# State-space stage with taps on VectorE and C spread from three bf16 parts; dense feed-forward with its second product turned

## The chip, the cores and the metric

The kernel runs on the 8 cores of one Trainium2 chip. Four cores work on each of the two batch elements; the first stages are computed by every core for both batches, the last ones for a core's own share of 256 tokens. The metric is the device time in microseconds of the slowest core. TensorE is PE, VectorE is DVE, ScalarE is ACT, GpSimd is POOL, and SyncE (SP) issues the DMAs.

## The reference

`x` is 2 x 1024 tokens of 128 features in fp32. Eight sublayers follow each other, each with a residual and a layer norm ahead. The change touches two of them. The first is a selective state-space layer:

```python
xz = hidden_states @ in_proj_w.T
x, z = jnp.split(xz, 2, axis=-1)                       # 256 channels each
xc = conv_general_dilated(x, conv_w, 4 taps, causal, one filter per channel) + conv_b
u = silu(xc)
dt_low, Bp, Cp = jnp.split(u @ x_proj_w.T, [8, 8 + 16], axis=-1)
dt = dt_low @ dt_proj_w.T + dt_proj_b
delta = jax.nn.softplus(dt + dt_proj_b)
A = -jnp.exp(A_log)                                    # 256 x 16
# per batch b, channel d, state n, over the tokens l:
#   state = exp(delta * A) * state + delta * B * u;   y += state * C
y = (y + u * D) * silu(z)
return y @ out_proj_w.T
```

The other is the third sublayer, two retention layers that each end with a dense feed-forward:

```python
h = jax.nn.gelu(h @ ffn_w1[i] + ffn_b1[i], approximate=False)   # 128 -> 512
X = h @ ffn_w2[i] + ffn_b2[i] + Y                               # 512 -> 128
```

## The kernel before

The kernel is a row of stages. In each stage the five engines run their own programs, ordered by semaphores only; between stages all engines meet at a barrier. PSUM has 8 banks of 128 x 512 fp32.

**The state-space stage** (`mamba_stage`, L270) works feature-major: 128 channels on the partitions, 1024 tokens of one batch along a row. There are 2 batches x 2 halves of 128 channels. Its first part, here called the lead, makes u, the gate, B, C and delta. The convolution is done by PE: VectorE multiplies the input projection's weights by each tap (L536), and PE then adds four shifted products for every block of 512 tokens (`conv`, L349: 8 blocks, 32 fp32 products, which are 64 rows in the trace). ScalarE applies silu while it takes the blocks out of PSUM (L459), `project` (L357) makes the 40 rows of B, C and dt, `time_step` (L365) widens dt to 128 channels, and `gate_block` (L373) makes z. The blocks go round all 8 banks in the order of the list `LEAD`. softplus is computed as max(z, 0) plus ln(1 + e^-|z|), or a short series where that is small: VectorE makes -|z| (L555), ScalarE the exponential, the logarithm and a square (`logs`, L472 to L477), VectorE four passes (`softplus`, L561 to L564).

The second part has 64 units, one for each batch, half and state, in that order: n is the innermost. Unit m is spread over the engines:

- SP loads row n of B from DRAM onto all 128 partitions (L333), 512 KB, into one of 3 slots. The rows were stored once per batch (L326).
- POOL multiplies it with delta times u (L524) into `inp`, which has 2 buffers.
- ScalarE writes the decay exp(delta * A) into one of two PSUM pairs (L485), once the scan two units back is over.
- VectorE scans (L574, `scan`) and multiplies the state with the spread C (L581, `read_out`).
- PE spreads C over the partitions: a one-column selection of the identity, 32 rows in fp32, times the rows of B and C (`spread`, L380), two products of 512 columns into the one PSUM pair of C, once the read product of unit m - 1 is over. Then it adds the read product of unit m - 1 into the sum bank with the identity as weights (`total`, L394), two more fp32 products.

PE's program runs spread(m) and then total(m - 1). After 16 units VectorE multiplies the sum by the gate (`gates`, L589), and at the end of a batch PE makes the output projection (L402), which VectorE adds to x (L569). Two of the four softplus stand ahead of the first unit, the others behind the read products of m = 1 and m = 3. ScalarE loads a new table whenever the function changes between silu, exponential and logarithm.

**The dense feed-forward** (stages f20 and f21) uses `moe_stage` (L1937) with one expert and no router. Its 1024 tokens are two groups of 512. For each group PE makes four products of 512 columns (L1994), ScalarE gelu (L2054), and PE then the second product by token tiles: a bias product (L2005) and 4 tiles x 4 parts with hid as weights and 128 columns each (L2009), after which VectorE adds the bank to the stream (L2093). Group 1 starts its first products behind group 0's second.

In the trace an fp32 matrix product has two rows, a bf16 product one.

## Time and profile before

| what | value |
|---|---|
| median of 3 runs | 1508.59 us (1507.21 to 1562.79) |
| the profiled execution | 1514.51 us, span of its slowest core 1512.7 us |
| spans of the 8 cores | 1492.6 to 1512.7 us, granted clock 0.804 to 0.818 |
| busy share | PE 82%, PE weight loads 42%, DVE 54%, ACT 32%, POOL 18% |
| state-space stage | 24.6 to 382.7 us of the span |
| stages f20, f21 | from 561.5 and from 660.0 us, some 23 us each |

Shares are means over stages that are bound by different engines. A row of the profile names the line of the code, the engine, what is written and read, and the count; the idle time at a row's end is what its engine waited just before, with the work that released it. The granted clock is TensorE's: 1.00 is 2.4 GHz and 0.50 is 1.2 GHz.

### The profile page before, as it was taken

To read this page: it belongs to the slowest core of one execution; us is meant where nothing else is said; L and a number is where in the kernel's file an instruction comes from. 1 tells how busy PE (TensorE), PEld (TensorE's weight loads), DVE (VectorE), ACT (ScalarE), POOL (GpSimd) and SP (SyncE) were. 2 spreads that over 40 slices of the span, in tenths; PEclk is the share of its full clock that TensorE was granted. 3 is DMA by queue.
4 is the path that set the end of the run, shared out by engine and by line. 5 is a ranking of instruction groups with operands and counts; after the bars stand their busy time and mean duration, and the time that the engine had idled before them with its cause. 6 is when DMAs were issued, how large, how long until landed. Compare 5 with 4: busy or idle time off the path is not lost. (4 is left out here: it accounts for less than half of the span.)

```text
span 1512.7 us, 15897 instructions; the slowest of 8 cores (1492.6 to 1512.7 us)
## 1 busy us (share of the span) xinstructions
PE 1233.1 (82%) x5627; PEld 628.5 (42%) x5627; DVE 823.0 (54%) x1753; ACT 485.7 (32%) x697; POOL 267.6 (18%) x188
## 2 busy tenths in 40 slices
PE   3948999999667877968758998799848998568997
PEld 2312334333435655645323443476613443322446
DVE  2278887888666632715657770422456672345304
ACT  2282222222311222123203556334312456221233
POOL 0034664654002611610200000000010000200000
PEclk9968999999658858978856999799955899755558
DMA  3123454453400000001350100000350100031000
GB/s 110 22 79 83 126 135 115 128 126 81 138 0 31 1 0 1 1 1 40 132 120 1 33 2 2 8 0 1 136 139 1 33 2 2 3 77 29 1 1 4
DMA packets 21134, 73.47 MB, mean 49 GB/s; under 512 B 4830, under 2 KB 9310, under 8 KB 18718
## 3 DMA queue, kind: packets, MB, share of 16 engines
q1 hardware_dynamic: 21054, 72.45, 17.6%
q8 instruction: 45, 0.74, 0.2%
q14 instruction: 35, 0.29, 0.1%
HBM read 67.58 MB, written 4.39 MB: 48 GB/s over the span
## 5 line engine op out<-in xcount | busy, mean ns | idle before, releaser
L1299 DVE TENSOR_REDUCE small<-psum 128x1 f32<-128x512 f32 (+3 forms) x384 | 194.1, 551 | 100.8 <-PE psum L1187 67.2
L380 PE MATMUL psum<-scratch,constants 32*128 32x512 f32 x256 | 132.1, 636 | 26.5 <-DVE products L581 26.5
L574 DVE TENSOR_TENSOR_SCAN scratch<-psum,scratch 128x1024 f32<-128x1024 f32 x64 | 146.1, 2282 | 0.0
L524 POOL TENSOR_TENSOR scratch<-scratch,normed 128x1024 f32<-128x1024 f32 x43 | 103.4, 2405 | 171.2 <-DVE scratch L599 91.3
L485 ACT ACTIVATE psum<-weights,small 128x1024 f32<-128x1024 f32 x64 | 71.5, 1118 | 191.0 <-DVE scratch L574 191.0
L394 PE MATMUL psum<-products,constants 128*128 128x512 f32 x256 | 131.3, 637 | 0.0
L2009 PEld LDWEIGHTS psum<-weights,scratch 128*128 128x128 f32 x960 | 119.7, 200 | 23.6 <-issue 17.2
L2009 PE MATMUL psum<-weights,scratch 128*128 128x128 f32 x960 | 124.4, 286 | 1.6 <-DVE expert_weights L1930 0.5
L1187 PE MATMUL psum<-weights 72*128 72x512 bf16 (+3 forms) x192 | 70.7, 427 | 50.2 <-DMA weights<-q_parts 45.4
L2097 DVE SCALAR_TENSOR_TENSOR x_stream<-psum,expert_weights,x_stream 128x128 f32<-128x128 f32 x192 | 54.0, 344 | 98.8 <-PE psum L2009 87.2
L2054 ACT ACTIVATE scratch<-psum,weights 128x512 f32<-128x512 f32 x96 | 66.0, 687 | 107.9 <-PE psum L1994 107.9
L581 DVE TENSOR_TENSOR products<-scratch,psum 128x1024 f32<-128x1024 f32 x64 | 78.1, 1220 | 32.3 <-PE psum L380 27.3
L1245 ACT ACTIVATE scratch<-psum 128x1024 f32<-128x1024 f32 (+1 forms) x64 | 56.1, 916 | 118.9 <-PE psum L1169 118.9
L380 PEld LDWEIGHTS psum<-scratch,constants 32*128 32x128 f32 x256 | 44.0, 190 | 109.0 <-DVE products L581 69.2
L1994 PE MATMUL psum<-scratch,weights 128*128 128x512 f32 (+1 forms) x192 | 77.1, 550 | 3.9 <-ACTq L2040 2.2
L394 PEld LDWEIGHTS psum<-products,constants 128*128 128x128 f32 x256 | 45.0, 195 | 82.5 <-issue 82.2
L1187 PE MATMUL psum<-scratch 72*128 72x512 bf16 (+3 forms) x192 | 69.4, 396 | 4.1 <-DVE scratch L1279 2.1
L1994 PE MATMUL psum<-normed_t,weights 128*128 128x512 f32 x96 | 63.1, 787 | 6.6 <-ACTq L2040 6.6
L1190 PE MATMUL psum<-constants_bf 128*128 128x128 bf16 x256 | 64.3, 254 | 0.0
L1167 PE MATMUL psum<-weights 75*128 75x512 bf16 (+3 forms) x192 | 55.3, 371 | 9.7 <-issue 3.5
L1187 PEld LDWEIGHTS psum<-weights 72*128 72x128 bf16 x192 | 20.6, 111 | 92.7 <-DMA weights<-q_parts 45.8
L1534 DVE TENSOR_REDUCE small<-psum 128x1 f32<-128x512 f32 x48 | 32.2, 689 | 47.9 <-PE psum L1461 24.8
(357 smaller groups left out, 1941.8 us busy)
## 6 DMA issues: line engine op xcount, KB each, us to landing
normed<-b_rows SPq DMA_DIRECT2D x43, 512.0 KB, 4.7
normed_again<-b_rows SPq DMA_DIRECT2D x21, 512.0 KB, 4.6
weights<-in_retention SPq DMA_DIRECT2D x1, 5068.5 KB, 19.1
weights<-in_gated_layer SPq DMA_DIRECT2D x1, 5036.5 KB, 15.9
weights<-k_parts SPq DMA_DIRECT2D x24, 192.0 KB
weights<-in_wide_experts SPq DMA_DIRECT2D x1, 4193.0 KB, 12.8
k_parts<-scratch SPq DMA_DIRECT2D x18, 128.0 KB, 2.4
weights<-q_parts SPq DMA_DIRECT2D x12, 192.0 KB
```

The costliest lines, as they stand in the source:

```text
L380: ins = nc.tensor.matmul(c.bank(C_BANK + g), c.ident[0:BC, NSTATE + n:NSTATE + n + 1].to_broadcast([BC, P]), proj[b][0:BC, g * GRP:(g + 1) ...
L394: ins = nc.tensor.matmul(c.bank(SUM_BANK + g), c.ident, read[:, m % 2, g * GRP:(g + 1) * GRP], start=False, stop=m % NSTATE == NSTATE - 1)
L485: nc.scalar.activation(decay[m % 2], delta[b][:, k, :], ACT.Exp, scale=neg_a[:, k, n:n + 1]).then_inc(s_dec, 1)
L524: nc.gpsimd.tensor_tensor(inp[:, m % 2, :], du[b][:, k, :], b_slots[m % B_SLOTS], ALU.mult).then_inc(s_inp, 1)
L574: nc.vector.tensor_tensor_scan(state[:, m % 2, :], decay[m % 2], inp[:, m % 2, :], 0.0, ALU.mult, ALU.add).then_inc(s_st, 1)
L581: nc.vector.tensor_tensor(read[:, m % 2, :], state[:, m % 2, :], c_all, ALU.mult).then_inc(s_rd, 1)
L1187: ins = nc.tensor.matmul(bank[:, 0:hi - lo], q_buf[r][0:PROD_ROWS, h * SEQ + i * P:h * SEQ + n], k_buf[r][0:PROD_ROWS, h * SEQ + lo:h * SE ...
L1190: ins = nc.tensor.matmul(bank[:, hi - lo - P:hi - lo], c.ident_bf, mask, start=False, stop=True, skip_group_check=True)
L1299: nc.vector.tensor_reduce(dst, bank[:, 0:hi - lo], AX.X, ALU.max, negate=True).then_inc(s_max, 1)
L1994: nc.tensor.matmul(bank_of((e * nf + q) % 4), w1(e, f), src, start=True, stop=True).then_inc(s_h, 1)
L2009: ins = nc.tensor.matmul(bank[:, t * P:(t + 1) * P], hid[:, slot(g, e), f, t * P:(t + 1) * P], w2(e, f), start=(f == 0 and not own), stop= ...
L2054: nc.scalar.activation(hid[:, slot(g, e), f, :], bank_of((e * nf + q) % 4), func, bias=b1(e, f)).then_inc(s_ra, 1)
```

## The change

In the state-space stage:

- PE no longer convolves. It makes the plain input projection (`raw`, two products of 512 columns for each half and batch), ScalarE takes it out of PSUM with the last tap as scale and the bias (`first_tap`), and VectorE adds the other three taps in place, each a pass over 1023, 1022 or 1021 columns that reads the PSUM pair shifted (`other_taps`). Silu is then a pass of ScalarE from SBUF. `conv_w` is loaded as 8 columns instead of 1024. Evacuations are of whole pairs (1024 columns).
- B and C are split for each batch into a bf16 high, middle and low part, stacked on 96 partitions (`high_part`, `rest_part`, `middle_part`, `low_part`), and `spread` selects from them with bf16 weights (`part_rows`): one bf16 product where there was an fp32 one.
- inp and state have 3 buffers, row slots are 4; all rows of B and C are stored. The next stage's weights are loaded behind the fourth row load, and the second batch's rows are stored there.
- Only the first softplus stands ahead of the units; the others follow m = 1, 14 and 17, and the second batch's split, exponentials and logarithms stand between the units of ScalarE and VectorE. POOL's du products move to m = 5, 20 and 23.

The feed-forward gets a stage of its own: both groups' first products come in a row, the second product is turned (feature-major, 512 columns, w2 as weights), ScalarE copies it out, PE transposes it by token tiles and VectorE adds it, the last group in two halves.

PE, from the lead's projections to the first units. Before (`conv` is above these rows; L357 makes B, C and dt, L365 dt's widening, L373 the gate, L389 the skip sums, L380 the spread, L394 the sum):

```order
L357 MATMUL psum<-weights 40x512 x4
L349 MATMUL psum<-normed_t,scratch 128x512 x5
L349 MATMUL psum<-normed_t,scratch 128x511
L349 MATMUL psum<-normed_t,scratch 128x510
L349 MATMUL psum<-normed_t,scratch 128x509
L349 MATMUL psum<-normed_t,scratch 128x512 x4
L365 MATMUL psum<-scratch,weights 128x512 x4
L357 MATMUL psum<-weights 40x512 x4
L373 MATMUL psum<-normed_t,weights 128x512 x4
L365 MATMUL psum<-scratch,weights 128x512 x4
```

The changed kernel, its whole lead and the first two units (L350 all input projections, L363 B, C and dt, L370 the widening, L390 the skip sums, L381 the spread, L395 the sum):

```order
L350 MATMUL psum<-normed_t,weights 128x512 x16
L363 MATMUL psum<-weights 40x512 x4
L370 MATMUL psum<-scratch,weights 128x512 x4
L363 MATMUL psum<-weights 40x512 x4
L370 MATMUL psum<-scratch,weights 128x512 x4
L390 MATMUL psum<-weights,scratch 128x512 x2
L381 MATMUL psum<-scratch,part_rows_bf 128x512 x4
L395 MATMUL psum<-products,constants 128x512 x2
L381 MATMUL psum<-scratch,part_rows_bf 128x512 x2
```

The 32 shifted products are gone and 8 plain ones have come in their place; the order of spread and sum is kept.

VectorE, from the first softplus to the second unit. Before (L561 to L564 softplus, L599 delta times u, L574 scan, L581 read product):

```order
L561 SCALAR_TENSOR_TENSOR scratch<-scratch 128x1024
L562 SCALAR_TENSOR_TENSOR normed_again<-normed_again,scratch 128x1024
L563 TENSOR_TENSOR normed_again<-normed_again,scratch 128x1024
L564 SCALAR_TENSOR_TENSOR weights<-weights,normed_again 128x1024
L599 TENSOR_TENSOR scratch<-weights 128x1024
L561 SCALAR_TENSOR_TENSOR scratch<-scratch 128x1024
L562 SCALAR_TENSOR_TENSOR scratch<-scratch 128x1024
L563 TENSOR_TENSOR scratch<-scratch 128x1024
L564 SCALAR_TENSOR_TENSOR weights<-weights,scratch 128x1024
L574 SCALAR_TENSOR_TENSOR scratch<-psum,scratch 128x1024
L581 TENSOR_TENSOR products<-scratch,psum 128x1024
```

The changed kernel (L614 to L617 softplus, L655 delta times u, L603 the second batch's dt out of PSUM, L627 scan, L634 read product):

```order
L614 SCALAR_TENSOR_TENSOR scratch<-scratch 128x1024
L615 SCALAR_TENSOR_TENSOR scratch<-scratch 128x1024
L616 TENSOR_TENSOR scratch<-scratch 128x1024
L617 SCALAR_TENSOR_TENSOR weights<-weights,scratch 128x1024
L655 TENSOR_TENSOR weights<-weights 128x1024
L603 TENSOR_SCALAR weights<-psum,small 128x1024 x2
L627 SCALAR_TENSOR_TENSOR scratch<-psum,scratch 128x1024
L634 TENSOR_TENSOR products<-scratch,psum 128x1024
L627 SCALAR_TENSOR_TENSOR scratch<-psum,scratch 128x1024
L634 TENSOR_TENSOR products<-scratch,psum 128x1024
L614 SCALAR_TENSOR_TENSOR scratch<-scratch 128x1024
```

The second softplus has gone from ahead of the first scan to behind the second read product.

ScalarE, end of the lead. The changed kernel (L473 B, C and dt out of PSUM, L464 silu, L477, L483 and L485 the bf16 parts, L524 a one-column exponential, L490 exponential, L497 logarithm, L498 square):

```order
L473 ACTIVATE scratch<-psum 40x512 x2
L464 ACTIVATE weights<-weights 128x1024
L477 ACTIVATE scratch<-scratch 32x1024
L464 ACTIVATE weights<-weights 128x1024
L483 ACTIVATE scratch<-scratch 32x1024
L485 ACTIVATE scratch<-scratch 32x1024
L524 ACT_TABLE_LOAD
L524 ACTIVATE small<-small 128x1
L490 ACTIVATE scratch<-scratch 128x1024 x2
L497 ACT_TABLE_LOAD
L497 ACTIVATE scratch<-scratch,one 128x1024
L498 ACTIVATE scratch<-scratch,small 128x1024
```

Before, these places held the gates' silu (L463) and then table, exponential, table, logarithm and square, twice. The three passes for the parts are new, and the two exponentials now share a table.

The core of the diff:

```diff
-    B_SLOTS = 3
+    B_SLOTS, DEPTH = 4, 3
...
-            def conv(b, i):
-                k, g = divmod(i, GB)
-                bank = lead_bank(("conv", b, i))
-                at = b * SEQ + g * GRP
-                for back in range(NCONV):
-                    skip = back if g == 0 else 0
-                    ins = nc.tensor.matmul(bank[:, skip:GRP], tap_w[:, NCONV - 1 - back, k * P:(k + 1) * P],
-                                           c.ht[:, at + skip - back:at + GRP - back], start=back == 0, stop=back == NCONV - 1)
-                ins.then_inc(s_pp, 1)
+            def in_proj(what, half, b):
+                for g in range(GB):
+                    at = b * SEQ + g * GRP
+                    ins = nc.tensor.matmul(c.bank(2 * PAIR[what] + g), w["in_w"][:, half * P:(half + 1) * P], c.ht[:, at:at + GRP], start=True, stop=True)
                 ins.then_inc(s_pp, 1)
...
+                pe.wait_ge(s_mm, b + 1)
+                pe.wait_ge(s_low, b + 1)
                 for g in range(GB):
-                    ins = nc.tensor.matmul(c.bank(C_BANK + g), c.ident[0:BC, NSTATE + n:NSTATE + n + 1].to_broadcast([BC, P]),
-                                           proj[b][0:BC, g * GRP:(g + 1) * GRP], start=True, stop=True)
+                    ins = nc.tensor.matmul(c.bank(C_BANK + g), c.part_rows[:, NSTATE + n:NSTATE + n + 1].to_broadcast([PARTS * BC, P]),
+                                           bc_parts[b][:, g * GRP:(g + 1) * GRP], start=True, stop=True)
...
+            def other_taps(b, k):
+                x, src = u[b][:, k, :], pair(PAIR["raw", b, k])
+                dve.wait_ge(s_pre, NC_ * b + k + 1)
+                for back in range(1, NCONV):
+                    ins = nc.vector.scalar_tensor_tensor(out=x[:, back:], in0=src[:, 0:SEQ - back], scalar=tap(k, NCONV - 1 - back), in1=x[:, back:],
+                                                         op0=ALU.mult, op1=ALU.add)
...
-        moe_stage(c, f"f2{i}", c.ht, lw, c.x if i else c.a, 4, ACT.Gelu, experts=1, weighted=False)
+        feed_forward_stage(c, f"f2{i}", c.ht, lw, c.x if i else c.a)
```

PE's program in the new stage (NG = 2 groups, NF = 4 parts; `parts` is (0, 0, 4), (1, 0, 2), (1, 2, 4)):

```python
for g in range(NG):
    for f in range(NF):
        nc.tensor.matmul(c.bank(NF * g + f), w1(f), grp(src_t, g), start=True, stop=True).then_inc(s_h, 1)
for g in range(NG):
    pe.wait_ge(s_ra, g + 1)
    nc.tensor.matmul(c.bank(g), w["b2"], c.ident[0:1, 0:1].to_broadcast([1, GRP]), start=True, stop=False)
    for f in range(NF):
        pe.wait_ge(s_ra, NF * g + f + 1)
        ins = nc.tensor.matmul(c.bank(g), w2(f), hid[:, g, f, :], start=False, stop=f == NF - 1)
    ins.then_inc(s_y, 1)
for i, (g, lo, hi) in enumerate(parts):
    pe.wait_ge(s_cp, i + 1)
    for t in range(lo, hi):
        ins = nc.tensor.transpose(turned_bank(i)[:, (t - lo) * P:(t - lo + 1) * P], total[:, g, t * P:(t + 1) * P], c.ident[:])
    ins.then_inc(s_turn, 1)
```

## Rows read from the trace of the kernel before

**Rows 1.** The page's part 5; columns: line, engine, operation, count, busy, mean, idle.

```profile
L574 DVE TENSOR_TENSOR_SCAN scratch<-psum,scratch 128x1024 f32<-128x1024 f32 x64 | 146.1, 2282 | 0.0
L524 POOL TENSOR_TENSOR scratch<-scratch,normed 128x1024 f32<-128x1024 f32 x43 | 103.4, 2405 | 171.2 <-DVE scratch L599 91.3
L485 ACT ACTIVATE psum<-weights,small 128x1024 f32<-128x1024 f32 x64 | 71.5, 1118 | 191.0 <-DVE scratch L574 191.0
...
L581 DVE TENSOR_TENSOR products<-scratch,psum 128x1024 f32<-128x1024 f32 x64 | 78.1, 1220 | 32.3 <-PE psum L380 27.3
```

**Rows 2.** Busy time by stretch: span; PE, PEld, VectorE, ScalarE, POOL; clock, DMA.

```profile
24.60:100.60 76.00, 56.81 (x120) 21.85 (x120) 27.39 (x30) 36.16 (x41) 6.55 (x2) 0.85 0.16 44
100.60:140.00 39.40, 29.90 (x41) 10.11 (x42) 33.69 (x22) 12.74 (x13) 16.19 (x8) 0.68 0.39 85
140.00:374.90 234.90, 230.57 (x508) 83.22 (x506) 200.94 (x123) 62.40 (x56) 135.96 (x58) 1.00 0.46 120
374.90:382.70 7.80, 6.09 (x38) 4.40 (x36) 2.66 (x4) 0.00 (x0) 0.00 (x0) 1.00 0.00 0
```

**Rows 3.** Timeline of one unit: start, duration, engine, line, operation, [idle].

```profile
204.09 1.98 PE L380 MATMUL psum<-scratch,constants 32*128 32x512 f32 x4
...
206.00 1.98 PE L394 MATMUL psum<-products,constants 128*128 128x512 f32 x4
...
207.92 1.98 PE L380 MATMUL psum<-scratch,constants 32*128 32x512 f32 x4
```

**Rows 4.** Timeline of the first units, with PE at the lower clock.

```profile
100.60 2.28 DVE L574 TENSOR_TENSOR_SCAN scratch<-psum,scratch 128x1024 f32<-128x1024 f32 x1
...
104.06 2.28 DVE L574 TENSOR_TENSOR_SCAN scratch<-psum,scratch 128x1024 f32<-128x1024 f32 x1
...
104.20 3.78 PE L380 MATMUL psum<-scratch,constants 32*128 32x512 f32 x4 [20.58 <-DVE products L581]
...
107.90 3.78 PE L394 MATMUL psum<-products,constants 128*128 128x512 f32 x4
...
109.22 2.66 DVE L561 SCALAR_TENSOR_TENSOR scratch<-scratch 128x1024 f32<-128x1024 f32 x1
```

**Rows 5.** Timeline of the lead, up to the first input product on POOL.

```profile
26.12 19.10 PE L349 MATMUL psum<-normed_t,scratch 128*128 128x512 f32 x40 [2.44 <-DVE scratch L536]
...
79.69 1.28 ACT L472 ACT_TABLE_LOAD   x1
...
85.57 1.22 DVE L561 SCALAR_TENSOR_TENSOR scratch<-scratch 128x1024 f32<-128x1024 f32 x1 [8.95 <-ACT normed_again L477]
...
91.79 6.55 POOL L524 TENSOR_TENSOR scratch<-scratch,normed 128x1024 f32<-128x1024 f32 x2 [91.34 <-DVE scratch L599]
```

**Rows 6.** Busy time of two stretches elsewhere, columns as in rows 2.

```profile
1262.00:1283.00 21.00, 18.14 (x139) 6.23 (x138) 0.78 (x2) 16.18 (x20) 0.00 (x0) 1.00 0.00 1
412.20:442.00 29.80, 20.29 (x33) 7.47 (x33) 22.79 (x160) 4.30 (x8) 0.00 (x0) 0.50 0.00 0
```

**Rows 7.** Timeline of PE: a bf16 pair of 512 columns at either clock.

```profile
1194.68 1.06 PE L1167 MATMUL psum<-scratch 75*128 75x512 bf16 x2
...
1265.95 0.55 PE L1167 MATMUL psum<-weights 75*128 75x512 bf16 x2 [0.25 <-ACT scratch L1245]
```

**Rows 8.** Timeline of f20 on PE, and its last addition on VectorE.

```profile
561.52 5.83 PE L1994 MATMUL psum<-normed_t,weights 128*128 128x512 f32 x8 [1.42 <-ACTq L2040]
...
569.25 3.84 PE L2009 MATMUL psum<-weights,scratch 128*128 128x128 f32 x32
572.92 3.60 PE L1994 MATMUL psum<-normed_t,weights 128*128 128x512 f32 x8
...
578.41 5.46 PE L2009 MATMUL psum<-weights,scratch 128*128 128x128 f32 x32
...
583.92 0.69 DVE L2093 TENSOR_TENSOR normed<-normed,psum 128x512 f32<-128x512 f32 x1 [10.11 <-PE psum L2009]
```

**Rows 9.** The page's part 6: row loads; KB each, us to landing.

```profile
normed<-b_rows SPq DMA_DIRECT2D x43, 512.0 KB, 4.7
```

More of the change, by code:

```diff
@@ L305, in mamba_stage @@
-    use_of = {what: m for m, what in enumerate(LEAD)}
-    by_dve = lambda m: LEAD[m][0] == "dt"
-    evacuations = lambda m: sum(by_dve(x) == by_dve(m) for x in range(m + 1))
-    ACT_USES, DVE_USES = sum(not by_dve(m) for m in range(len(LEAD))), sum(by_dve(m) for m in range(len(LEAD)))
-    names = ("dve tap_weights skip_ready dt_bias a_exp a_ready lead_product evacuated_act evacuated_dve abs_ready exp_ready log_ready delta_ready du_ready "
-             "rows_stored b_loaded_0 b_loaded_1 b_loaded_2 c_spread decay_ready input_ready state_ready read_ready read_summed y_ready out_proj out_added")
+    pair = lambda i: c.psum[:, 2 * i:2 * i + 2, :].rearrange("p a b -> p (a b)")
@@ new lines, in mamba_stage @@
+    decay = [c.psum[:, x:x + 2, :].rearrange("p a b -> p (a b)") for x in DECAY_BANKS]
+    c_all = pair(C_BANK // 2)
+    tap = lambda k, t: w["conv_w"][:, k * NCONV + t:k * NCONV + t + 1]
+    LEAD = [("raw", 0, 0), ("raw", 0, 1), ("gate", 0, 0), ("gate", 0, 1), ("raw", 1, 0), ("gate", 1, 0), ("gate", 1, 1), ("raw", 1, 1),
+            ("proj", 0, 0), ("dt", 0, 0), ("dt", 0, 1), ("proj", 1, 0), ("dt", 1, 0), ("dt", 1, 1)]
+    PAIR = dict(zip(LEAD, [0, 1, 2, 3, 0, 2, 3, 1, 2, 3, 0, 1, 2, 3]))
@@ L322, in _, with store_rows @@
             c.clear(sp)
[L323 to L327 removed]
+            def store_rows(b):
+                sp.wait_ge(s_proj, GB * (b + 1))
+                sp.dma_start(c.dram_bc[b * BC:(b + 1) * BC, :], proj[b][0:BC, :]).then_inc(s_rows, 16)
@@ new lines, in raw, with gate_block, project @@
+            def raw(b, k):
+                in_proj(("raw", b, k), k, b)
+            def gate_block(b, k):
+                in_proj(("gate", b, k), NC_ + k, b)
+            def project(b):
+                pe.wait_ge(s_u, NC_ * (b + 1))
+                for g in range(GB):
+                    for k in range(NC_):
+                        ins = nc.tensor.matmul(c.bank(2 * PAIR["proj", b, 0] + g)[0:NROW, :], w["xproj_w"][:, k * NROW:(k + 1) * NROW],
+                                               u[b][:, k, g * GRP:(g + 1) * GRP], start=k == 0, stop=k == NC_ - 1)
+                ins.then_inc(s_pp, 1)
@@ L375, in spread, with time_step @@
+            def time_step(b, k):
+                for g in range(GB):
+                    pe.wait_ge(s_proj, GB * b + g + 1)
+                    ins = nc.tensor.matmul(c.bank(2 * PAIR["dt", b, k] + g), w["dt_w"][BC:NROW, k * P:(k + 1) * P], proj[b][BC:NROW, g * GRP:(g + 1) * GRP],
+                                           start=True, stop=True)
+                ins.then_inc(s_pp, 1)
             def spread(m):
@@ new lines, in silu_gate, with evacuate_proj, high_part @@
+            def silu_gate(b, k):
+                act.wait_ge(s_pp, done_at["gate", b, k])
+                nc.scalar.activation(gate[b][:, k, :], pair(PAIR["gate", b, k]), ACT.Silu).then_inc(s_gate, 1)
+            def evacuate_proj(b):
+                act.wait_ge(s_pp, done_at["proj", b, 0])
+                for g in range(GB):
+                    nc.scalar.activation(proj[b][0:NROW, g * GRP:(g + 1) * GRP], c.bank(2 * PAIR["proj", b, 0] + g)[0:NROW, :], ACT.Copy).then_inc(s_proj, 1)
+            def high_part(b):
+                act.wait_ge(s_proj, GB * (b + 1))
+                nc.scalar.activation(bc_parts[b][0:BC, :], proj[b][0:BC, :], ACT.Copy).then_inc(s_hi, 1)
@@ L599, in _ @@
             nc.vector.tensor_tensor(du[0][:, 0, :], delta[0][:, 0, :], u[0][:, 0, :], ALU.mult).then_inc(s_du, 1)
-            softplus(0, 1)
+            for k in range(NC_):
+                evacuate_step(1, k)
             for m in range(UNITS):
@@ L611, in _ @@
                 if m == 1:
+                    softplus(0, 1)
+                if m == 3:
+                    rest_part(1)
+                    minus_abs(1, 0)
+                if m == 6:
+                    low_part(1)
+                if m == 4:
+                    minus_abs(1, 1)
+                if m == 14:
                     softplus(1, 0)
-                if m == 3:
+                if m == 17:
                     softplus(1, 1)
```

317 lines of the change are left out of this document (183 added, 134 removed).

## The prediction

> **What bounds the kernel now.** The profiled execution took 1514.51 us (span 1512.7), 5.9 more than the median of the three runs shown, 1508.59; the sum below is made against it and its difference is then taken from the median. The change touches two places: the state-space stage, and the two feed-forward stages f20 and f21. Everything between keeps its code.
>
> I read first the page's groups [rows 1]. 64 scans of 2.28 us and 64 read products of 1.22 us show that the stage has 64 units (2 batches x 2 channel halves x 16 states), and the 27.3 us that the read products waited for L380 on PE show that VectorE isn't the engine that sets their pace. Then a table by stretch [rows 2]: the stage runs from 24.6 to 382.7. It spends 76.0 us before the first scan (the lead), of which VectorE works 27.4 and ScalarE 36.2, and PE 56.8; in the long middle PE is busy 230.6 of 234.9 us at the full clock of 2.4 GHz, VectorE 200.9. Then one unit [rows 3]: the spread of C (L380) starts at 204.09, the sum (L394) at 206.00, the next spread at 207.92. A unit takes 3.83 us, all of it PE's: two pairs of fp32 products of 512 columns, 1.91 us a pair. VectorE's own need is seen where PE didn't hold it [rows 4]: scan to scan 100.60 to 104.06, 3.46 us. The lead is one chain [rows 5]: 19.1 us of convolution products from 26.12, and only at 79.69 does ScalarE load the table for the first exponential; softplus begins at 85.57, the first input product on POOL at 91.79, the first scan at 100.60, late because the second softplus is ahead of it on VectorE and lost time beside POOL.
>
> **Prices.** VectorE pass over 1024 columns: 1.22 [rows 1, 5]. ScalarE pass: 1.12 [rows 1]; the Identity, Copy and half-size passes are priced the same. Table load 1.28 [rows 5]. POOL product 2.35 (half of 6.55 is 3.28 where it collided) [rows 1, 5]; the group's mean is 2.41, raised by the collision. An fp32 product of 512 columns at 2.4 GHz: 0.87 (four in 3.60, the end's drain taken off [rows 8]); at 1.2 GHz 1.85 (a pair from 104.20 to 107.90 [rows 4]). A bf16 pair of 512 columns: 0.55 busy at 2.4 GHz, 1.06 at 1.2 GHz [rows 7]; those rows have 75 rows of weights instead of 96.
>
> **The lead.** Removed: 32 convolution products on PE. Added: 12 tap passes on VectorE (L587, PSUM in, so none of them has two SBUF inputs), 4 first taps on ScalarE, the split of B and C in three parts for batch 0. Moved behind the first scan: the second softplus, the second batch's minus_abs, and the second batch's exponentials.
> From 24.6: the first raw pair takes 1.8 at 2.4 GHz or 3.7 at 1.2 GHz; I take 2.6, since the old convolution began at low clock but 2.4 us later after idling. First tap 1.1: 28.3. Twelve taps of 1.22 are 14.6, and the fourth group waits some 1.3 for its first tap, because that one stands behind two gate passes and a silu on ScalarE: 44.2. PE's raw(1,1) waits for the taps of both halves of batch 0 (35.6) and its bank order lets it end at 39.4; the four products of project(0) end at 42.9. From 43.0 ScalarE is the chain: two half evacuations (together 1.1), silu, high part, silu, two passes for the middle part (5.6), table and a tiny exponential (1.5), two exponentials (2.2), table (1.3), Ln and Square (2.2): 13.9, so 56.9. VectorE's rest_part, two step evacuations and two minus_abs lie beside it. Softplus 4.9, the du product 1.2, POOL's first input 2.35, and handovers of 0.2: the first scan at 65.6. It was 100.6: **35.0 gained**. Bounds: 33 if the first products run at 1.2 GHz and ScalarE's exponential waits for VectorE, with 6 more if PE's later products (project, time step) do too: 27; 36.5 if nothing waits.
> The row stores and loads of B are hidden: proj(0) is out at 44, its store and first row loads (4.7 us to landing [rows 9]) end before 63. SP's new wait for proj(1) sits ahead of row load 4; proj(1) is out at 58, and load 4 needs the first input product (65.6) anyway, so nothing is queued behind it in vain. The load of the next stage's weights moves behind the fourth row load; its stage is 260 us away.
>
> **The units.** PE loses the fp32 spread: 3.83 - 1.91 + 0.43 is about 2.4 us of PE per unit at 2.4 GHz, below VectorE's 3.46. So VectorE becomes the bound: 64 x 3.46 = 221.4. To this come VectorE's other passes in the stretch: three softplus (one more than before) 14.7; rest, low and two minus_abs 4.9; beside a POOL product each of these six insertions loses what its first pass overlaps (L561: 2.66 for 1.22 beside POOL's L515 [rows 4]), 1.1 x 6 = 6.6 with POOL now three inputs ahead, bounds 0 and 2.0 x 6; three pairs of gates with their wait for PE 4.5, two output additions 1.4, the batch boundary (start_sums and project_out between sums) 1.5; ScalarE's stall at m = 10, where two table loads and four passes are 7.1 against 4.6 of slack plus what the prefetched unit gives, 1.2. PE falls to 1.2 GHz where VectorE's softplus leaves it idle: it did so before (0.68 of full speed on the mean from 100.6 to 140 [rows 2]); at m = 14 and 17 that costs 4.9 - 3.46 for some four units, 6; after the early insertions PE's slower pace is covered by VectorE's own extra passes. Sum 262.2 against 274.3 before (100.6 to 374.9): **12.1 gained**. The tail (374.9 to 382.7 [rows 2]) loses only the wait for the previous sum, **0.3**.
> That the unit count times 0.37 is 24 and only 12 are left is the price of moving a softplus and the split behind the first scan.
>
> **The feed-forward stages.** Before, 32 short products per group took 3.84 us at 2.4 GHz and 5.46 where the clock fell in them [rows 8]; first matmul 561.52 to last addition 584.6 is 23.1 us. Now the first products of both groups run in one row: 5.83 and 4 x 0.87 are 9.3; then ten products of 512 columns 8.9; ScalarE's copy of the last group's first half 0.5, PE's transposes about 1.0 for the last four tiles (short products at 0.12 [rows 8], plus the wait), the last addition half as wide 0.4: 20.8 with handovers. **2.3 each**, of which 1.6 is the clock drop that a denser PE should not have; 4.7 for both. Bounds: 0.7 each without the drop, so 1.4; 6 at most. The turned product on its own (4 x 0.87 = 3.5 against 3.84) is worth next to nothing.
> The first weight load is half as wide now; its gain of less than 1 us isn't in the sum, only in the range.
>
> Sum: 35.0 + 12.1 + 0.3 + 4.7 = 52. Profiled execution 1514.5 - 52 = 1462; median **1457**.
>
> **The clock in the units** is what I can't read off this trace. PE will work 2.4 of 3.46 us, with a gap of 1.0 in each unit, which no unit of before had. The nearest row at such a share: 1262 to 1283, PE busy 18.1 of 21.0 us with short gaps (0.25 at 1265.95 [rows 7]), granted clock 1.00 [rows 6]; I take that one, so the clock stays. Below it, 412 to 442 has PE busy 20.3 of 29.8 at 0.50 [rows 6], but there it came in cold with single products between VectorE's.
> The Trainium skill, page "TensorE: Matmul & The Clock Gate", section "A second HAM failure mode: psum-queue depth-cycling", speaks against the change: a kernel whose PE idles briefly between groups while it goes round PSUM banks has its clock swing between both levels. By that rule the stage would be in rival 1; the first row of [rows 6] disagrees with it, the second doesn't.
>
> **Rivals.**
> 1. *The clock swings.* At 1.2 GHz a unit's PE work is 3.70 (sum [rows 4]) + 0.9 (bf16 pair [rows 7]) + 0.3 = 4.9 us, so PE bounds it again. About half of the units low: 64 x 1.4 x 0.5, less the insertions that hide it, +30: 1487. Chance 0.17.
> 2. *The clock is low through all units* (the other side). 64 x 4.9 = 314 plus 15 for gates and boundaries is 329, 67 more than forecast: 1524, slower than before by 1%. It decides from some 77% of the units at 1.2 GHz (52 of 67). For it speaks only the second row of [rows 6]; against it that at 1.2 GHz PE would be busy all the time, and where it was so, after 104.20, it came back to the full clock of the next stretch [rows 2, 4]. Chance 0.05.
> 3. *The row broadcasts can't follow.* 512 KB per 3.46 us is 152 GB/s where 120 was the mean [rows 2]. If they hold the old 3.83, 60 x 0.37 = +22: 1479. Against it: a fourth slot, and landing in 4.7 us [rows 9] with three units (10.4 us) of notice. Chance 0.06.
> 4. *The lead is longer*, because ScalarE and VectorE hand over more often than I counted or project and time step run cold: +8 to +12: 1467. Chance 0.12.
> 5. *My forecast*, 1457, with a range of its own of 1445 to 1470: chance 0.60.
>
> **How the numbers follow.** Low end: no collisions with POOL (-6.6), no cold units (-6), lead -1.5: 1443. High end 1490 takes in rival 4, 3 and the swinging clock at half; beyond lie rival 2 and its stronger forms, and a little below the low end: 0.15 together. A measurement can tell about 2% (30 us) from no change: faster means below 1478, slower above 1539. Rivals 4 and 5 are below 1478 (0.72), so is half of rival 3 and a quarter of rival 1: 0.79 faster. Same 0.18; slower 0.03, for rival 2 with a longer lead on top.
>
> **What the profile will show.** Right: first scan near 65 (wrong above 75); scans 3.46 apart with read products waiting for nothing, against 3.83 now; the granted clock at 1.00 between units 20 and 64 (rival 1 or 2 if it is under 0.9, and then spreads or sums end the read products' waits); scans (L627) that wait for POOL, and POOL for row loads, would show rival 3; f20 and f21 near 21 us from first product to last addition.

## The result, and the profile after

| | before | after |
|---|---|---|
| median, us | 1510.57 (4 runs) | 1459.78 (1455.36 to 1465.44, 4 runs) |
| ratio, 95% interval | | 0.9661 [0.9614, 0.9707] |
| profiled execution, span of its slowest core | 1512.7 | 1462.2 |
| norm ahead of the state stage to the norm behind it, cores 0 / 1 / 4 | 368.3 / 369.4 / 373.6 | 321.5 / 319.6 / 321.9 |
| the same around f20 | 30.4 / 30.7 / 30.7 | 28.1 / 28.2 / 27.9 |
| the same around f21 | 30.7 / 30.7 / 30.7 | 27.8 / 27.9 / 27.8 |

The last three rows are lengths from the first statistics instruction (L110) of one norm to that of the next; below they are "the state section" and "the f20 (f21) section". They are good to some 2 us, where a whole execution varies by more, since some executions have one die disturbed. Where I give no interval, I compare sections. A gap is the time from the start of one scan to the start of the next; the gap of unit m begins at its scan.

The page after, part 5 (core 1), against [rows 1]:

```profile
L627 DVE TENSOR_TENSOR_SCAN scratch<-psum,scratch 128x1024 f32<-128x1024 f32 x64 | 146.0, 2282 | 1.2 <-ACT psum L506 1.0
...
L381 PE MATMUL psum<-scratch,part_rows_bf 96*128 96x512 bf16 x128 | 42.6, 417 | 84.4 <-DVE products L634 84.4
...
L634 DVE TENSOR_TENSOR products<-scratch,psum 128x1024 f32<-128x1024 f32 x64 | 78.1, 1220 | 4.1 <-PE psum L381 2.1
```

The sides have changed: read products wait 2.1 us for the spread of C, 27.3 before, and the spread waits 84.4 us for read products. By stretch (core 1, columns as in [rows 2]): the lead, four pieces of the units, the tail, the f20 and f21 sections.

```profile
23.74:64.22 40.48, 36.56 (x67) 12.76 (x68) 31.63 (x30) 32.91 (x34) 2.47 (x2) 0.83 0.23 84
64.22:105.00 40.78, 24.91 (x46) 9.06 (x44) 40.41 (x23) 12.97 (x12) 22.82 (x10) 0.70 0.37 120
105.00:139.00 34.00, 20.12 (x48) 7.46 (x48) 32.61 (x20) 15.72 (x14) 18.82 (x8) 0.95 0.39 134
139.00:174.00 35.00, 20.27 (x40) 7.85 (x40) 32.71 (x21) 7.66 (x7) 18.96 (x9) 0.76 0.25 84
174.00:325.20 151.20, 104.76 (x292) 42.11 (x292) 147.36 (x91) 45.03 (x41) 94.19 (x41) 1.00 0.37 127
325.20:332.80 7.60, 5.79 (x36) 4.33 (x36) 2.71 (x5) 0.00 (x0) 0.00 (x0) 1.00 0.00 0
502.40:530.60 28.20, 22.61 (x52) 9.84 (x52) 5.67 (x28) 10.74 (x18) 0.00 (x0) 0.82 0.00 1
598.70:626.50 27.80, 22.24 (x52) 9.70 (x52) 5.69 (x28) 10.70 (x17) 2.29 (x1) 0.82 0.00 0
```

Lead 40.5 for 76.0, units 261.0 for 274.3, tail 7.6 for 7.8. This sets core 1 of one execution beside core 0 of the other; core by core the leads of 0 / 1 / 4 are 42.6 / 40.5 / 42.5 for 76.0 / 76.9 / 79.0. Over all 8 cores the state section is 320.9 on the mean, for 369.0. In the long piece VectorE is busy 147.4 of 151.2 us and PE 104.8. One unit there, against [rows 3]:

```profile
201.85 2.28 DVE L627 TENSOR_TENSOR_SCAN scratch<-psum,scratch 128x1024 f32<-128x1024 f32 x1
...
201.99 0.60 PE L381 MATMUL psum<-scratch,part_rows_bf 96*128 96x512 bf16 x2 [1.13 <-DVE products L634]
...
202.43 1.88 PE L395 MATMUL psum<-products,constants 128*128 128x512 f32 x4
...
205.30 2.28 DVE L627 TENSOR_TENSOR_SCAN scratch<-psum,scratch 128x1024 f32<-128x1024 f32 x1
```

Scan to scan is 3.45, and 50 or 51 of the 63 gaps on cores 0 and 1 are under 3.5. PE's bf16 pair and the sum leave it idle for 1.13 us.

### The profile page after: what moved, and what is told of

The parts are those of the page before. It is cut to its first block and busy times, and to the rows that moved or that the text cites. A ratio compares the mean times of both kernels' runs of the same rounds, so it can differ in the third digit from the quotient of the medians.

```text
span 1462.2 us, 15426 instructions; the slowest of 8 cores (1439.7 to 1462.2 us)
## 1 busy us (share of the span) xinstructions
PE 1129.3 (77%) x5371; PEld 584.5 (40%) x5371; DVE 846.8 (58%) x1763; ACT 492.1 (34%) x702; POOL 266.1 (18%) x188
## 5 line engine op out<-in xcount | busy, mean ns | idle before, releaser
L627 DVE TENSOR_TENSOR_SCAN scratch<-psum,scratch 128x1024 f32<-128x1024 f32 x64 | 146.0, 2282 | 1.2 <-ACT psum L506 1.0
L395 PE MATMUL psum<-products,constants 128*128 128x512 f32 x256 | 131.1, 637 | 1.1 <-DVE products L634 1.1
L506 ACT ACTIVATE psum<-weights,small 128x1024 f32<-128x1024 f32 x64 | 71.6, 1121 | 169.5 <-DVE scratch L627 169.5
L2075 PEld LDWEIGHTS psum<-weights,scratch 128*128 128x128 f32 x832 | 103.5, 198 | 21.4 <-issue 16.1
L2075 PE MATMUL psum<-weights,scratch 128*128 128x128 f32 x832 | 107.3, 284 | 1.4 <-DVE expert_weights L1996 0.5
L381 PE MATMUL psum<-scratch,part_rows_bf 96*128 96x512 bf16 x128 | 42.6, 417 | 84.4 <-DVE products L634 84.4
L2120 ACT ACTIVATE scratch<-psum,weights 128x512 f32<-128x512 f32 x80 | 55.1, 689 | 91.1 <-PE psum L2060 91.1
L634 DVE TENSOR_TENSOR products<-scratch,psum 128x1024 f32<-128x1024 f32 x64 | 78.1, 1220 | 4.1 <-PE psum L381 2.1
L395 PEld LDWEIGHTS psum<-products,constants 128*128 128x128 f32 x256 | 52.9, 207 | 47.8 <-issue 37.4
L1256 PE MATMUL psum<-constants_bf 128*128 128x128 bf16 x256 | 64.3, 254 | 0.0
L381 PEld LDWEIGHTS psum<-scratch,part_rows_bf 96*128 96x128 bf16 x128 | 8.5, 101 | 137.4 <-DVE products L634 132.5
L1235 PE MATMUL psum<-constants_bf 128*128 128x128 bf16 x256 | 55.8, 230 | 0.0
L561 POOL TENSOR_TENSOR scratch<-weights,normed 128x1024 f32<-128x1024 f32 x16 | 37.6, 2354 | 90.0 <-DVE weights L655 61.3
```

The costliest lines, as they stand in the source:

```text
L395: ins = nc.tensor.matmul(c.bank(SUM_BANK + g), c.ident, read[:, m % 2, g * GRP:(g + 1) * GRP], start=False, stop=m % NSTATE == NSTATE - 1)
L506: nc.scalar.activation(decay[m % 2], delta[b][:, k, :], ACT.Exp, scale=neg_a[:, k, n:n + 1]).then_inc(s_dec, 1)
L627: nc.vector.tensor_tensor_scan(state[:, m % DEPTH, :], decay[m % 2], inp[:, m % DEPTH, :], 0.0, ALU.mult, ALU.add).then_inc(s_st, 1)
L634: nc.vector.tensor_tensor(read[:, m % 2, :], state[:, m % DEPTH, :], c_all, ALU.mult).then_inc(s_rd, 1)
L1235: ins = nc.tensor.matmul(c.bank(KEY_BANK + 2 * (u % 2) + m)[:, 0:P], mask, c.ident_bf, start=False, stop=True, skip_group_check=True)
L1256: ins = nc.tensor.matmul(bank[:, hi - lo - P:hi - lo], c.ident_bf, mask, start=False, stop=True, skip_group_check=True)
```

## The experiments

Each is the changed kernel with the edit shown, unless said otherwise. State sections are of cores 0 / 1 / 4.

**The spread in fp32 again.**

```diff
-c.part_rows[:, NSTATE + n:NSTATE + n + 1].to_broadcast([PARTS * BC, P]), bc_parts[b][:, g * GRP:(g + 1) * GRP]
+c.ident[0:BC, NSTATE + n:NSTATE + n + 1].to_broadcast([BC, P]), proj[b][0:BC, g * GRP:(g + 1) * GRP]
```

> The changed kernel with one thing undone: C's rows are spread by an fp32 product again, with the three bf16 parts still made but not used. Theory (the spread's passes on TensorE set the old distance of the units): spread 1.88 us and summing 1.88 us per unit are 3.76 us of TensorE against 3.46 us of VectorE, scans come to lie 3.8 us apart and the kernel takes about 1482 us (64 times 0.35 more, less the units that softplus stretches anyway). Rival (the deeper buffers and the read products all on VectorE set the distance, the spread is hidden): scans stay 3.46 us apart and the time stays within 3 us of 1460.

Median 1507.67, ratio to the kernel before 0.9942 [0.9898, 0.9986]; state section 362.8 / 359.4 / 361.6, 40 us longer. Steady scans are 3.82 apart, so PE's passes did set the old distance and buffers did not. But the time missed the theory's 1482 by far: 0.37 a unit is 24 us at most. Gap by gap (core 1) the 39 us between the first and the last scan are 14 in steady units, 12 in units 16 to 21, 6 in units 0 to 10, and 7 at the gates of units 32 and 48 and just behind them. Four stretches of the units (core 1) and some rows of PE show the clock there:

```profile
66.80:120.00 53.20, 49.41 (x71) 15.92 (x70) 43.77 (x28) 16.38 (x15) 27.16 (x12) 0.69 0.34 109
120.00:140.00 20.00, 20.00 (x41) 6.90 (x40) 16.45 (x11) 11.14 (x11) 11.48 (x6) 0.97 0.43 128
140.00:180.00 40.00, 29.64 (x48) 10.22 (x48) 30.70 (x21) 6.10 (x6) 14.54 (x8) 0.78 0.21 70
180.00:365.00 185.00, 182.05 (x393) 65.77 (x392) 153.59 (x94) 47.57 (x43) 100.51 (x43) 0.97 0.36 110
```

```profile
92.24 3.78 PE L381 MATMUL psum<-scratch,constants 32*128 32x512 f32 x4
95.94 3.78 PE L395 MATMUL psum<-products,constants 128*128 128x512 f32 x4
99.66 3.78 PE L381 MATMUL psum<-scratch,constants 32*128 32x512 f32 x4
103.36 3.78 PE L395 MATMUL psum<-products,constants 128*128 128x512 f32 x4
```

At 1.2 GHz a unit of fp32 spread and sum takes 7.4 us of PE (92.24 to 99.66), with VectorE waiting: units 19 to 21 have gaps of 5.15, 7.42 and 5.99. The bf16 pair brings it to 4.2, from one spread to the next behind unit 17 of the kernel after:

```profile
163.99 1.03 PE L381 MATMUL psum<-scratch,part_rows_bf 96*128 96x512 bf16 x2 [8.91 <-DVE products L634]
...
168.23 1.06 PE L381 MATMUL psum<-scratch,part_rows_bf 96*128 96x512 bf16 x2
```

The gaps there stay at 3.46 all the same. So the spread's worth is 24 us at most at the full clock, and up to 4 us per unit (7.42 for 3.46) at the low one.

**The same in a kernel without the long VectorE stretches at units 14 and 17** (the shared softplus, the last but one experiment below).

> The kernel with the shared softplus, and the fp32 spread of C in it. In the changed kernel that spread made the state stage 40 us longer (320 to 361), though 0.37 us for each of 64 units is only 24. Theory (the rest is units at the 1.2 GHz clock, into which TensorE falls when VectorE's softplus of units 14 and 17 leaves it idle): without those two stretches the fp32 spread costs 20 to 28 us on 305, the stage takes 325 to 333 us, and the clock of TensorE stays at 1.00 from unit 15 on. Rival (the spread costs 40 us wherever it stands): 342 us or more.

State section 332.0 / 329.7 / 343.7, for 304.6 / 304.9 / 304.7: +27 and +25 on cores 0 and 1, as the theory has it, +39 on core 4. Of all 8 cores six have 328.5 to 332.0, and cores 2 and 4 have 343.7. Cores 0 and 4, 67 to 140 and 140 to 337, in this order:

```profile
67.00:140.00 73.00, 68.00 (x127) 23.04 (x126) 63.37 (x40) 34.66 (x32) 45.55 (x20) 0.89 0.40 130
140.00:337.00 197.00, 191.80 (x426) 69.47 (x425) 169.69 (x105) 54.38 (x49) 121.71 (x53) 1.00 0.34 112
```

```profile
67.00:140.00 73.00, 68.41 (x102) 22.30 (x102) 52.71 (x32) 30.96 (x29) 34.24 (x16) 0.72 0.33 101
140.00:337.00 197.00, 191.80 (x426) 69.58 (x425) 169.57 (x106) 56.62 (x51) 128.84 (x56) 1.00 0.38 120
```

From 140 on the clock is 1.00 on both. Core 4 lost its 12 us before, where it had 0.72 for 0.89: the same PE busy time did 102 records for 127. So the low clock, not the spread as such, makes the difference between 25 and 40. It doesn't need the stretches at units 14 and 17: core 4 met it behind the insertions of units 1 to 6 (gaps of 7.42, 7.42 and 6.04 at units 9 to 11, for 3.72, 4.31 and 3.46 on core 0). Why two cores met it and six did not is open.

**The convolution on TensorE again**, tap weights made by VectorE, no taps on VectorE, one silu on ScalarE.

```diff
-in_proj(("raw", b, k), k, b)
+for g in range(GB):
+    for back in range(NCONV):
+        skip = back if g == 0 else 0
+        ins = nc.tensor.matmul(bank[:, skip:GRP], tap_w[:, NCONV - 1 - back, k * P:(k + 1) * P], c.ht[:, at + skip - back:at + GRP - back], ...)
...
-other_taps(b, k)
```

> The changed kernel with the convolution made by TensorE again, from four weight matrices scaled tap by tap (64 fp32 products in place of 16), ScalarE then taking one silu and VectorE no tap; the new order of the lead stays. Theory (the taps' move is what shortens the lead): TensorE's work ahead of the first scan grows by 48 products of 0.9 us at the full clock, about 43 us for 36.5 that were there, only the part for batch 0 and the time steps bounding the scan; the first scan comes 20 to 40 us later and the kernel takes 1480 to 1500 us. Rival (it is the order, one half's softplus ahead of the first scan, that shortens the lead): first scan less than 8 us later, 1460 to 1468 us.

The count in that text is wrong: 32 products of raw and 8 of gate stand in place of 16, 24 more, not 48, and 24 x 0.9 is 21.6. State section 341.8 / 341.8 / 342.6, +21; the profiled slowest core took 1479.1. PE (core 1; the stage starts at 25.73, the first scan at 88.61):

```profile
27.25 15.48 PE L359 MATMUL psum<-normed_t,scratch 128*128 128x512 f32 x32 [2.43 <-DVE scratch L576]
42.58 3.60 PE L350 MATMUL psum<-normed_t,weights 128*128 128x512 f32 x8
46.01 7.02 PE L359 MATMUL psum<-normed_t,scratch 128*128 128x512 f32 x16
...
63.25 3.63 PE L370 MATMUL psum<-weights 128*40 128x512 f32 x8
```

The lead is 62.9 for 40.5, and PE runs without a break up to the projection. It starts 1.5 us later, once VectorE has made the tap weights. So some 22 of the lead's 35 us (20 to 22 by core) come from the taps' move, and what they are worth is PE's time.

**Two of VectorE's three taps left out.**

```diff
-for back in range(1, NCONV):
+for back in range(1, 2):
```

> The changed kernel with only one of the three taps that VectorE adds (the other two are left out of the convolution, so the outputs are not the reference's). Eight passes of 1.28 us less on VectorE ahead of the first scan. Theory (VectorE's chain of taps sets the lead): first scan 8 to 10 us earlier, about 31 us after the stage's start. Rival (TensorE's products or ScalarE's queue close behind take over at once): less than 4 us earlier.

The rival holds, and more: 10 us less of VectorE move the first scan by next to nothing: it comes 40.3 us behind the stage's start, for 40.5. From the stage's table load (26.32 here, 23.74 in the kernel after) to the first evacuation of the projection it is 17.6 for 18.0 us, and the state section is 319.3 / 318.9 / 321.2. PE's rows, here and in the kernel after:

```profile
26.36 13.97 PE L350 MATMUL psum<-normed_t,weights 128*128 128x512 f32 x32 [0.94 <-PEq L68]
40.26 3.63 PE L363 MATMUL psum<-weights 128*40 128x512 f32 x8
```

```profile
23.78 14.34 PE L350 MATMUL psum<-normed_t,weights 128*128 128x512 f32 x32 [0.94 <-PEq L68]
38.05 3.63 PE L363 MATMUL psum<-weights 128*40 128x512 f32 x8
```

All 16 products, those of batch 1 too, stand ahead of batch 0's projection in PE's row; the taps lie beside them. The one trace of a tap in it is batch 1's first product, which starts at 30.99, 0.3 us late, behind the taps of the first half; that is the difference between the two rows.

**The second softplus ahead of the first scan**, as before the change (`softplus(0, 1)` moved from behind unit 1 to ahead of unit 0).

> The changed kernel with the softplus of the first batch's second half ahead of the first scan, where it was before, and not after unit 1. Theory (VectorE has no idle stretch ahead of the first scan or behind it, so the work only moves): first scan 6 to 8 us later, the units shorter by the same 8 to 10 us, the kernel within 3 us of 1460. Rival (the deferral is a gain of its own): 6 us or more slower, about 1467 us.

The stage starts at 26.01 and the first scan at 75.2: a lead of 49.2, 8.7 more. From first to last scan it is 252.7 us for 257.5, 4.8 less. State section 323.3 / 323.5 / 323.7, and 324.3 on the mean of all 8 cores, for 320.9. Most of the work only moves; deferring it gains some 3 us.

**All three undone.**

> The changed kernel with three parts undone together: the spread in fp32, the convolution on TensorE, and the second half's softplus ahead of the first scan. One by one they cost about 40, 22 and 2 us in the state stage, whose length was 320. Theory (they lie in different stretches and add up): 382 to 386 us, more than the 368 to 374 of the kernel before. Rival (they overlap, since the softplus ahead of the first scan takes one of the stretches away in which TensorE fell to the low clock, and the fp32 spread is cheaper then): 365 to 376 us, as before.

389.2 / 394.3 / 383.9: they add up, past the 368 to 374 of the kernel before. Over all 8 cores, which spread from 376 to 403, the mean is 386.0; the three costs one by one (38.7, 22.0 and 3.4 by the same mean) give 385.0. The leads are 72.1 / 73.5 / 73.5, 3 to 6 us under those before, which is what the rest of the lead's new order brings. The units lose more than that: in the kernel before, no such long stretch stood at units 14 and 17; here PE falls to 1.2 GHz behind them and fp32 units follow at 5.1 to 7.4 us. So the order with those two softplus behind unit 13 looks good only together with the cheap spread. That is read from the gaps and not tested alone: this kernel also still makes the bf16 parts, which it doesn't use.

**Two buffers and three row slots** (`B_SLOTS, DEPTH = 3, 2`).

> The changed kernel with two input and state buffers and three row slots in place of three and four. Theory (GpSimd has 1.1 us to spare in a unit of 3.46 us and its rows land in 3.8 us, so the depth hardly matters in the steady units): scans stay 3.46 us apart and the state stage takes 319 to 325 us. Rival (the third buffer takes up GpSimd's contention with VectorE's longer stretches): state stage 5 us or more longer.

319.5 / 318.7 / 317.9, 50 or 51 gaps under 3.5, and 319.5 on the mean of 8 cores for 320.9: the third buffer and fourth slot bring nothing.

**The feed-forward stages as before, and then with only the row of first products** (second product by token tiles).

> The changed kernel with both feed-forward stages as they were. Theory (the two stages gain 2.3 to 2.9 us each, and nothing else hangs on them): each of the two, with the norm ahead of it, takes 30.4 to 30.7 us again for 27.8 to 28.2, the kernel about 1465 us. Rival (they gain nothing of their own; the shorter time is the clock that the stage ahead left): 28 us each.

> The changed kernel whose feed-forward stages have the first products of both groups in a row, but the second product by token tiles as before, not turned, with its bias row and no transposes. Theory (the row of first products, which keeps TensorE busy while ScalarE activates, brings nearly all of the gain, and the turned product next to nothing): 27.5 to 29 us for each of the two stages with its norm. Rival (the turned product brings it): 30 us or more each.

As before: 30.7 for both sections on all three cores, so the change gains 2.5 to 2.9 each. With the row only: 27.1 / 27.1 / 27.2 and 27.2 / 27.2 / 27.3, 0.5 to 1.1 us less than with the turned product. PE on core 1, row only, then the kernel after:

```profile
514.00 1.12 PE L2219 MATMUL psum<-weights,constants 1*128 1x512 f32 x2
515.05 3.84 PE L2223 MATMUL psum<-weights,scratch 128*128 128x128 f32 x32
518.82 1.12 PE L2219 MATMUL psum<-weights,constants 1*128 1x512 f32 x2
519.87 3.84 PE L2223 MATMUL psum<-weights,scratch 128*128 128x128 f32 x32
```

```profile
524.76 3.70 PE L2224 MATMUL psum<-scratch,weights 128*128 128x512 f32 x8
528.29 1.35 PE L2229 MATMUL psum<-constants,scratch 128*128 128x128 f32 x8
```

Both token-tile groups take 3.84, where the second took 5.46 before [rows 8]: the drop is gone with the row. Turned products take 3.70, but eight records of transposes trail. Yet the section behind f20 takes 71.6 / 71.6 / 71.7 us with the row and token tiles and 68.0 / 68.1 / 67.9 with the row and the turned product, so behind the row the turned product is 2 us ahead in all. The row with token tiles has the 71.6 or 71.7 on all 8 cores, the changed kernel 67.4 to 68.1 on all 8. Token tiles by themselves needn't cost this: with both stages as before, tiles included, the section takes 68.2 on six cores, these three among them, and 71.7 and 71.6 on cores 5 and 6.

**The second batch's softplus shared out.**

```diff
+nc.scalar.activation(e_of[:, k, :], delta[b][:, k, :], ACT.Abs)                  # in units 3 and 4; Exp then with scale -1
...
+nc.scalar.activation(bump, e, ACT.Relu, scale=-STEEP, bias=steep)                # and Identity with 13/16, Relu of z
...
+nc.gpsimd.tensor_tensor(log_of[:, k, :], log_of[:, k, :], bump, ALU.add)         # and terms * e, z + terms, each in its own unit
...
+nc.vector.tensor_tensor(series[:, k, :], series[:, k, :], log_of[:, k, :], ALU.min)
...
-softplus(1, 0)
...
-softplus(1, 1)
```

> The changed kernel with the second batch's softplus shared out: ScalarE takes both absolute values, the bump that keeps the logarithm out below the threshold, the added constant and the rectified step; GpSimd adds and multiplies in three of its idle thirds per half; VectorE keeps one minimum per half. The result is the same function. Theory (VectorE is what the units wait for and the other two have room: 2.3 us and 1.1 us a unit): 8 of VectorE's 10 instructions leave it, which took 14.7 for the softplus pair and 4.9 for the absolute values together with their contention, less 2.5 us for each minimum and some 1 us of contention for each of the six GpSimd instructions added: 8 to 14 us less, 1447 to 1452 us. Rival (GpSimd falls behind or its instructions hold VectorE up as long as VectorE's own took): 1457 us or more.

Median 1434.65, ratio to the kernel before 0.9507 [0.9484, 0.953], clear of the changed kernel's 0.9661: the fastest version here. State section 304.6 / 304.9 / 304.7, 15 to 17 less, a little beyond the expected 8 to 14. The rest of the 25 us is in sections whose code is the same (below). Core 1's units, 67 to 140 and 140 to 310:

```profile
67.20:140.00 72.80, 44.62 (x102) 16.43 (x100) 69.92 (x43) 35.83 (x33) 48.61 (x22) 0.89 0.43 136
140.00:310.00 170.00, 117.69 (x326) 47.15 (x326) 166.02 (x102) 53.38 (x48) 118.20 (x51) 1.00 0.41 127
```

The clock is 1.00 from 140 on, where it was 0.76 from 139 to 174. The gaps of units 14 and 17 went from 9.42 and 11.24 to 3.46 each, that of 16 from 6.62 to 4.83, those of 3 and 4 from 7.73 and 5.78 to 6.60 and 3.45. Each minimum costs 1.13, for 2.5 expected. Six GpSimd instructions more held VectorE up nowhere, where I had taken off some 1 us for each, and I had counted nothing for the clock, which is the 1.8 of unit 16. These three make the surplus.

**The same with token tiles in the feed-forward stages.**

> The kernel with the shared softplus, and the feed-forward stages with the first products in a row but the second product by token tiles. Theory (the token tiles are 0.8 us shorter than the turned product with its trailing transposes, in each stage, and the 3.6 us that the stage behind the first one took longer came from where TensorE's clock fell in it, by chance of the timing): 27.1 us for each stage with its norm, 67 to 68 us behind the first, the kernel about 1433 us. Rival (the 3.6 us hang on the token tiles themselves): 71.6 us behind the first again, the kernel about 1437 us.

Sections 27.0 / 27.0 / 27.1 and 27.2 each, and behind the first 71.6 on all three cores again, profiled execution 1434.66. The rival holds: with another timing ahead of it, the section is long again, 71.6 for the 67.3 that all three cores have with the turned product. The loss lies in one stretch, some 40 to 50 us behind the section's start. First the changed kernel with the row only, then the changed kernel itself (core 1), each as the whole section and as the stretch with the same work in it:

```profile
524.80:596.40 71.60, 58.95 (x262) 41.85 (x262) 39.47 (x91) 15.45 (x42) 31.20 (x37) 0.79 0.00 1
563.80:575.80 12.00, 12.00 (x45) 8.65 (x44) 5.98 (x13) 1.53 (x5) 9.10 (x12) 0.57 0.01 2
```

```profile
530.60:598.70 68.10, 55.41 (x262) 39.33 (x262) 39.66 (x91) 15.50 (x42) 31.11 (x37) 0.82 0.00 1
569.60:578.10 8.50, 8.50 (x44) 6.01 (x43) 5.94 (x13) 1.53 (x5) 6.36 (x9) 0.80 0.00 1
```

PE is busy all through this stretch in both, with a granted clock of 0.57 for 0.80, and that is 12.0 us for 8.5. Ahead of the stretch and behind it the two kernels keep step within 0.3 us. With the stages as before, where token tiles stand too, it is 8.6 at 0.80. Why PE is longer at the low clock there is open. The form of the second product alone doesn't decide it, since the kernel with the stages as before has both lengths, on different cores, and one core of one_tap, with the turned product, takes 74.5.

## Why the prediction was right, and where its steps were not

**The lead.** 35.0 forecast, 35.5 measured (first scan 40.5 us behind the stage's start, 41.0 forecast); core by core it is 33.4 / 36.4 / 36.5. One step of the chain failed: "PE's raw(1,1) waits for the taps of both halves". These taps end at 34.7, and PE comes to raw(1,1) only at 36.24, busy with products of its own until 38.0; one_tap shows that the taps bound next to nothing. I had the end of project(0) 18.3 us behind the stage's start (42.9 less 24.6) and it was 18.0 (41.7 less 23.74): the chain I named was wrong, and PE's own products happen to be as long. ScalarE's chain behind it, 13.9 forecast, took 13.8 (41.72 to 55.5). The same edit was thus worth what I said, for a partly wrong reason: the 22 us are 24 products that PE no longer makes (24 x 0.87 is 20.9), and its wait for the tap weights.

**The units.** 12.1 forecast, 13.3 measured. The 3.46 held. Two terms were mis-sized, in opposite directions. Cold PE after units 14 and 17, 6 forecast, is 1.8: the gap of unit 16, 6.62, against 4.84 (unit 48, with the same gates). Behind unit 17 PE is at 1.2 GHz too, and no scan waits for it. VectorE's wait at unit 16 shows it:

```profile
142.67 1.03 PE L381 MATMUL psum<-scratch,part_rows_bf 96*128 96x512 bf16 x2 [7.10 <-DVE products L634]
143.50 3.29 PE L395 MATMUL psum<-products,constants 128*128 128x512 f32 x4
...
148.17 1.99 PE L390 MATMUL psum<-weights,scratch 128*128 128x512 f32 x4 [1.38 <-DVE weights L642]
```

```profile
146.82 1.29 DVE L642 TENSOR_TENSOR weights<-psum,weights 128x512 f32<-128x512 f32 x2 [2.01 <-PE psum L395]
```

Contention with POOL, 6.6 forecast, is 10.5: seven passes of 1.22 took 3.29, 3.21, 2.41, 2.30, 2.40, 2.41 and 3.01. I had one such pass in each of the six insertions; unit 17's softplus has two, the second beside POOL's product for du, and that is why the gap of unit 17 is 11.24 where that of unit 14 is 9.42:

```profile
153.90 2.98 POOL L552 TENSOR_TENSOR scratch<-weights 128x1024 f32<-128x1024 f32 x1
...
154.94 3.01 DVE L615 SCALAR_TENSOR_TENSOR scratch<-scratch 128x1024 f32<-128x1024 f32 x1
```

In the run with two buffers this product comes 10 us later and the gap is 9.43. The two terms are 12.3 together for a forecast of 12.6, so the units came out right partly by luck. ScalarE's stall at unit 10 is 1.1 (1.2 forecast).

"That the unit count times 0.37 is 24 and only 12 are left" is true as a difference of the two kernels and misleading as the spread's worth: undone alone it costs 40, because fp32 units at 1.2 GHz take 5 to 7 us each, behind the stretches at units 14 and 17 and among the first eleven units. That the rest is the price of moving a softplus behind the first scan is right in kind: softplus_ahead gives back 4.8 us there and loses 8.7 in the lead.

**The feed-forward stages.** 2.3 each forecast. First product to last addition is 21.2 for f20 (509.06 to 530.28) and 20.9 for f21 (605.37 to 626.23), against 20.8, so 1.9 and 2.2; the sections have 2.3 to 2.9, some of it in the norm. The clock drop's 1.6 is confirmed by the 3.84 of both groups. "The turned product on its own [...] is worth next to nothing" was off: it costs 0.5 to 1.1 in its own stage. The 3.6 us behind f20 it saves only against the row with token tiles; against the kernel before the section there is the same (68.1 or 68.2 us before, 67.9 to 68.1 after, on cores 0, 1 and 4).

**What isn't in the sum.** The smaller first load brought nothing: the first norm starts at 14.63 / 13.41 / 12.61 for 14.64 / 13.16 / 12.7. Sections with unchanged code differ among cores and executions. From the norm behind the state stage to that of f20, core 1 took 161.4 before and 169.3 after, core 0 171.6 and 165.9, and with the shared softplus all three took 162.1 or 162.2; the section behind f21 takes 47.0 or 50.9. The slowest core of either profiled execution has one or more of the long ones, and these terms nearly cancel in the slowest core's time. The match of the total to 3 us owes something to that.

**The rivals.** The swinging clock (1) and the low clock (2) did not come: granted 1.00 from 174 to 325, at PE 69% busy with a gap of 1.1 us in every unit. The trace so disagrees, for this pattern, with the Trainium skill, page "TensorE: Matmul & The Clock Gate", section "A second HAM failure mode: psum-queue depth-cycling". In the units of core 1 the clock fell behind each idle time of PE of 3.2 to 8.9 us (by the idle times of L381), and not behind the 2.3 us at unit 10; on core 0 it stayed through an idle time of 3.8 us. Nor is a long idle time needed: in the lead dt's first 8 records (L370) took 5.72 us on core 1 and 3.67 on cores 0 and 4, with 0.8 us of idle time ahead of them on all three. The row loads (3) land in 3.8 us, and scans waited 0.2 us for POOL. The lead (4) was not longer.

## What to carry to other kernels

Ask what a cheap operation is worth at both clocks. The bf16 spread saves 0.37 us per unit at 2.4 GHz and up to 4 at 1.2 GHz, and so it makes an order affordable that leaves PE idle for 7 to 9 us now and then. When VectorE becomes the bound, its occasional long passes are the next thing to move; sharing out one softplus per half gave 15 to 17 us, some 7 of them through the cold PE (1.8) and the contention (1.2, 1.2, 1.2 and 1.8) that the passes had caused. Leave out work to see what bounds a stretch: VectorE looked like the lead's chain and 10 us less of it changed next to nothing. And look at the rows of a long gap before naming its cause: those of units 16 and 17 look alike, and one is the clock, the other a pass beside POOL.

## What I had not expected of the hardware

A VectorE pass whose operands are all in SBUF, started beside a GpSimd product, ended 1.1 us after that product's end: POOL's ran from 71.01 to 73.35, VectorE's from 71.14 to 74.43. All seven such passes among core 1's units do so, to 0.02 us. Scans and read products, which have an operand in PSUM, keep 2.28 and 1.22 beside the same POOL instruction.

```profile
71.01 2.34 POOL L561 TENSOR_TENSOR scratch<-weights,normed 128x1024 f32<-128x1024 f32 x1
...
71.14 3.29 DVE L614 SCALAR_TENSOR_TENSOR scratch<-scratch 128x1024 f32<-128x1024 f32 x1
```

And a stretch 40 us behind f20, with code of its own unchanged, took 3.5 us more, at a granted clock of 0.57 instead of 0.80, when f20 had the row with token tiles: on all 8 cores of both kernels that have it, for 2 of 8 with the stages as before and none with the turned product in the two kernels they are set against.
